# Shared-expert products with weights as the stationary operand, place products with swapped operands and fills, and two result tiles added by VectorE

**Profiler page.** The page is one execution under the profiler, slowest core; times in us unless marked ns, Lnnn a source line. Parts: engine busy times, 40 slices in busy tenths (PEclk is TensorE's granted clock), DMA queues, the critical chain, the costliest instruction groups (busy, mean ns, idle before and its releaser), DMA issues.

```text
span 343.7 us, 6120 instructions
## 1 busy us (share of the span) xinstructions
PE 302.0 (88%) x1590; PEld 242.3 (70%) x1590; DVE 230.6 (67%) x793; ACT 182.7 (53%) x544; POOL 120.5 (35%) x136
## 2 busy tenths in 40 slices
PE   1994758799979999999989448999999999989995
PEld 1783646598857777778767425688888778868874
DVE  4899998938363333333488577478888878778665
ACT  3768847582235545555166701477677467665310
POOL 1114233600344324434023001765552066656400
PEclk9998765999999999999999858799999999999999
DMA  8893000398322111112995100332221022222396
GB/s 246 258 414 147 0 0 3 97 389 325 114 71 77 46 42 52 63 63 69 381 435 218 61 0 9 101 103 83 76 82 44 0 76 80 93 93 78 98 375 216
DMA packets 15312, 44.51 MB, mean 129 GB/s; under 512 B 3120, under 2 KB 9520, under 8 KB 14640
## 3 DMA queue, kind: packets, MB, share of 16 engines
q1 hardware_dynamic: 9200, 30.67, 23.5%
q0 software_dynamic: 4608, 12.59, 11.6%
q10 hardware_dynamic: 1472, 0.87, 1.0%
HBM read 34.68 MB, written 9.44 MB: 128 GB/s over the span
## 4 chain that ended last, share of the span: by engine, by line
PE 70%; DVE 13%; DMA 6%; issue 3%; POOL 3%; ACT 2%; SPq 1%; DVEq 0%; ACTq 0%; POOLq 0%
PE bank L1437 55%; PE bank L1434 12%; DMA space<-results 3%; PE bank L1686 2%; DMA space<-in_ctxt 2%; PE bank L1757 1%; POOL xr L525 1%; DVE space L935 1%; DVE amq L889 1%; SPq L439 1%; DMA space<-ln_rows,token_i 1%; DVE space L973 1%; DVE stats L864 1%; DMA results<-space,result_i 1%; ACT ln L556 1%
## 5 line engine op out<-in xcount | busy, mean ns | idle before, releaser
L1437 PE MATMUL bank<-space 128*128 (+4 forms) x650 | 158.4, 384 | 2.8 <-DVE space L966 1.4
L1437 PEld LDWEIGHTS bank<-space 128*128 128x128 f32 (+1 forms) x650 | 109.8, 185 | 26.7 <-issue 2.8
L486 POOL DMA_INDIRECT space<-ln_rows,token_i x48 | 45.7, 952 | 79.1 <-PE bank L1434 30.1
L1272 DVE SCALAR_TENSOR_TENSOR space<-space,keep,bank 128x256 f32 x86 | 41.3, 480 | 40.1 <-PE bank L1437 24.3
L493 POOL DMA_INDIRECT results<-space,result_i x48 | 46.7, 973 | 54.7 <-DVE space L1272 54.4
L1434 PE MATMUL bank<-cst,space 128*128 128x128 f32 (+1 forms) x285 | 54.2, 286 | 13.2 <-DMA space<-in_ctxt 7.0
L1434 PEld LDWEIGHTS bank<-cst,space 128*128 128x128 f32 (+1 forms) x285 | 38.4, 147 | 25.6 <-issue 11.2
L704 ACT ACTIVATE space<-space 128x128 f32<-128x128 f32 x71 | 22.1, 311 | 39.9 <-DVE space L1292 39.9
L1292 DVE TENSOR_SCALAR space<-bank 128x256 f32<-128x256 f32 x71 | 30.2, 425 | 12.5 <-PE bank L1437 9.6
L661 ACT COPY space<-space 128x256 f32 x84 | 34.7, 413 | 0.1
L710 ACT COPY space<-bank 128x128 f32<-128x128 f32 (+1 forms) x86 | 24.8, 288 | 18.5 <-PE bank L1434 18.1
(11 more groups left out here) (201 smaller groups left out, 392.9 us busy)
## 6 DMA issues: line engine op xcount, KB each, us to landing
space<-in_w SPq DMA_DIRECT2D x1, 6528.0 KB, 20.3
space<-in_w SPq DMA_DIRECT2D x1, 6144.0 KB, 20.3
space<-results SPq DMA_DIRECT2D x8, 512.0 KB, 7.4
space<-in_gu SPq DMA_DIRECT2D x1, 3520.0 KB, 11.2
ln_rows<-ln SPq DMA_DIRECT2D x8, 256.0 KB, 10.8
space<-results SPq DMA_DIRECT2D x8, 256.0 KB, 4.9
space<-in_dn0a SPq DMA_DIRECT2D x1, 1408.0 KB, 14.2
xr<-in_x SPq DMA_DIRECT2D x4, 256.0 KB, 5.8
```

The lines of the kernel that those rows point to most:

```text
L486: nc.gpsimd.indirect_dma_start(xg[:, j % RING, :], None, ln_rows[f], bass.IndirectOffsetOnAxis(ap=token_i[:, j:j + 1], axis=0)).then_inc(i ...
L1272: nc.vector.scalar_tensor_tensor(out_tile, out_tile, keep[:, s:s + 1], bank[6 + s % 2][:, 0:D], ALU.mult, ALU.add).then_inc(t_y[f], 1)
L1437: return nc.tensor.matmul(dst, lhsT, rhs, start=start, stop=stop)
```

**Old kernel.**

- median of 3 runs: 345.95 us (344.57 to 347.55)
- profiled execution: 345.53 us, its span 343.7 us
- TensorE busy: 302.0 us (88%)
- VectorE busy: 230.6 us (67%)
- ScalarE busy: 182.7 us (53%)
- GpSimd busy: 120.5 us (35%)
- mean granted clock of TensorE: 0.943
- chain that ended last, by engine: TensorE 70%, VectorE 13%, DMA 6%, issue 3%, GpSimd 3%, ScalarE 2%

**Reference program.**

```python
# first layer: 8 experts, 2 chosen, plus a shared expert of 352 hidden units
gates = softmax(xf @ router_w.T)
topv, topi = lax.top_k(gates, 2)              # normalised to g
routed = sum_e((silu(xf @ wg_e) * (xf @ wu_e)) @ wd_e * g_e)
shared = (silu(xf @ sg) * (xf @ su)) @ sd
x = x + tanh(g_ffn[0]) * (routed + shared)
...
# second layer: attention, then 32 experts, 4 chosen, plus a shared expert of 128
scores = sqrt(softplus(flat @ router_w.T))
_, idx = lax.top_k(scores + expert_bias, 4)
out = sum_e(p_e * swiglu(clip(flat @ wg_e), clip(flat @ wu_e)) @ wd_e) + shared
x = x + tanh(g_ffn[1]) * out
```

**Modification.** There are three parts. In the first layer's shared expert, weights become the stationary operand and 256 tokens the moving one, so that the hidden units come out on the partitions; the turn and ScalarE's copy are gone, and VectorE writes hT itself. In the second layer the operands of the place products are swapped: the tile masks (64 columns) are stationary, the place masks (128 columns) move, and the result is copied by ScalarE and turned by TensorE; 8 and 24 products with zeros stand ahead of the slot products, and 12 instead of 10 behind them. In the first layer, tiles 0 and 1 are left out of `sum_results`: VectorE adds their shared outputs from PSUM and then their two result rows to the residual.

```diff
-BY_PE = [[(t, j) for t in range(NT) for j in range(2)],
+BY_PE = [[(t, j) for t in range(TPB, NT) for j in range(2)],
...
-WARM_TILES = 10
+WARM_TILES = 12
...
-        hT_bank, row_bank = bank[6], bank[7]
+        row_bank = bank[7]
+        columns_bank = bank[2][:, 0:P]
...
 ScalarE
-                nc.scalar.activation(sil[:, i % 2, :].rearrange("p (t w) -> p t w", t=TPB)[:, :, 0:hidden],
-                                     both[:, :, 0:hidden], ACT.Silu).then_inc(silu_done[f], 1)
+                nc.scalar.activation(sil[0:hidden, i % 2, 0:S], bank[4 + i % 2][0:hidden, 0:S], ACT.Silu
+                                     ).then_inc(silu_done[f], 1)
...
-            front_keep(F0, 0)
...
-                front_keep(F0, i)
...
+            act.wait_ge(columns_psum, 1)
+            nc.scalar.copy(columns, columns_bank[0:2 * F1.packed, :]).then_inc(columns_kept, 1)
             pairs(F1)
 VectorE
+                after(dve, down_done[f], i - 1)
+                nc.vector.tensor_tensor(hT[0:hidden, i % 2, :, :].rearrange("p t s -> p (t s)"), sil[0:hidden, i % 2, 0:S],
+                                        bank[4 + i % 2][0:hidden, S:2 * S], ALU.mult).then_inc(h_done[f], 1)
...
             def add_results(b):
-                dve.wait_ge(sums_psum[0], TPB * (b + 1))
+                if b == 0:
+                    dve.wait_ge(t_y_psum[0], F0.pairs + TPB)
+                    for t in range(TPB):
+                        last_added[t] = tick(nc.vector.scalar_tensor_tensor(xr[:, t, :], sum_of(0, t), gate[:, 2:3], xr[:, t, :],
+                                                                            ALU.mult, ALU.add))
+                    for j in range(F0.chosen):
+                        for t in range(TPB):
+                            dve.wait_ge(in_yk[0][t], 16)
+                            dve.wait_ge(dve_chain, last_added[t])
+                            ins = nc.vector.scalar_tensor_tensor(xr[:, t, :], yk[0][:, t, j, :], prob_g[:, j, t:t + 1],
+                                                                 xr[:, t, :], ALU.mult, ALU.add)
...
+                    return
 TensorE
+            def columns_of(g):
...
+                for t in range(NT):
+                    i = NT * g + t
+                    ins = mm(columns_bank[0:2 * m, :], both[:, :, i], at_pos[:, g, :, t], i == 0, i == n - 1)
...
+            def turn_columns():
+
+                m = F1.packed
+                pe.wait_ge(columns_kept, 1)
+                turn(row_bank[:, 0:2 * m], columns, ident[0:2 * m, 0:2 * m]).then_inc(rows_psum, 1)
...
-                for t in range(TPB):
+                for half in range(2):
                     for c in range(DC):
-                        at, tile = up_at(e) + c * 2 * hidden, P * (TPB * b + t)
-                        ins = mm(bank[4 + i % 2][:, D * t:D * t + 2 * hidden], lnT[:, c, tile:tile + P],
-                                 up[:, at:at + 2 * hidden], c == 0, c == DC - 1)
+                        at = up_at(e) + c * 2 * hidden + half * hidden
+                        ins = mm(bank[4 + i % 2][0:hidden, S * half:S * half + S], up[:, at:at + hidden],
+                                 lnT[:, c, S * b:S * b + S], c == 0, c == DC - 1)
...
-                for t in range(NT):
+                for t in range(0 if f else TPB, NT):
                     pe.wait_ge(in_yk[f][t], 16)
...
-            front_turn(F0, 0)
...
-                front_turn(F0, i)
+                front_down(F0, i, down_front)
                 if i + 2 < steps:
                     front_up(F0, i + 2, gu0_sb, F0.part_at)
...
-                front_down(F0, i, down_front)
...
+            keep_busy(8, 3)
             pe.wait_ge(softplus_ready, 2)
+            keep_busy(24, 3)
             place_choices(F1)
             keep_busy(WARM_TILES)
             for g in range(F1.chosen):
-                rows_of(F1, g)
+                columns_of(g)
+            turn_columns()
```

More of the change, by code:

```diff
@@ L264, in program @@
         part_flat = later(NT * E_MAX)
+        columns = later(P)[0:2 * F1.packed, :]
         above_flat = later(F1.chosen * NT * E_MAX, dt=BF16)
@@ L350, in program @@
         rows_psum = sem("rows_psum")
+        columns_psum = sem("columns_psum")
+        columns_kept = sem("columns_kept")
         tokens_known = sem("tokens_known")
@@ L364, in program @@
         h_done = per_ffn("h_done")
-        hT_psum = per_ffn("hT_psum")
-        hT_ready = per_ffn("hT_ready")
         down_done = per_ffn("down_done")
@@ L669, in front_silu @@
                 after(act, h_done[f], i - 1)
-                both = bank[4 + i % 2][:].rearrange("p (t w) -> p t w", t=TPB)
-                nc.scalar.activation(sil[:, i % 2, :].rearrange("p (t w) -> p t w", t=TPB)[:, :, 0:hidden],
-                                     both[:, :, 0:hidden], ACT.Silu).then_inc(silu_done[f], 1)
[L674 to L681, removed]
+                nc.scalar.activation(sil[0:hidden, i % 2, 0:S], bank[4 + i % 2][0:hidden, 0:S], ACT.Silu
+                                     ).then_inc(silu_done[f], 1)
             def pairs(F, tiles=None):
@@ L1309, in add_sums @@
             def add_sums(F, t, g):
-                dve.wait_ge(sums_psum[F.f], t + 1)
+                dve.wait_ge(sums_psum[F.f], t + 1 if F.f else t + 1 - TPB)
                 after(dve, dve_chain, last_added.get(t, 0))
@@ L1316, in add_results @@
             def add_results(b):
-                dve.wait_ge(sums_psum[0], TPB * (b + 1))
+                if b == 0:
[9 more added lines that the diff above has]
+                                                                 xr[:, t, :], ALU.mult, ALU.add)
+                            if j == 0:
+                                last_added[t] = tick(ins)
+                            else:
+                                ins.then_inc(x_done, 1)
+                    return
+                dve.wait_ge(sums_psum[0], TPB * b)
+                last_added.clear()
                 for t in range(TPB * b, TPB * b + TPB):
@@ L1363, in _ @@
             add_front(F0, 2, 2)
-            dve.wait_ge(hT_psum[0], len(F0.front_steps()))
             nc.vector.memset(hid[:, :, F0.hidden:], 0.0).then_inc(hid_padded, 1)
@@ L1628, in rows_of @@
                 rows = row_bank[:, 0:2 * m].rearrange("p (v m) -> p v m", v=2)
-                if F.f and g == 0:
-                    pe.wait_ge(placed, 1)
                 pe.wait_ge(at_ready[F.f], g + 1)
@@ L1636, in rows_of @@
                     ins.then_inc(rows_psum, 1)
+            def columns_of(g):
+                m, n = F1.packed, F1.chosen * NT
+                both = at_tile_flat[:, 0:2 * m * n].rearrange("p (w i) -> p w i", w=2 * m)
+                if g == 0:
+                    pe.wait_ge(placed, 1)
+                pe.wait_ge(at_ready[1], g + 1)
+                for t in range(NT):
+                    i = NT * g + t
+                    ins = mm(columns_bank[0:2 * m, :], both[:, :, i], at_pos[:, g, :, t], i == 0, i == n - 1)
+                if g == F1.chosen - 1:
+                    ins.then_inc(columns_psum, 1)
+            def turn_columns():
+                m = F1.packed
+                pe.wait_ge(columns_kept, 1)
+                turn(row_bank[:, 0:2 * m], columns, ident[0:2 * m, 0:2 * m]).then_inc(rows_psum, 1)
             def end_pairs(F):
@@ L1683, in front_down @@
                 hidden = F.parts[e]
-                pe.wait_ge(hT_ready[F.f], i + 1)
+                pe.wait_ge(h_done[F.f], i + 1)
                 for t in range(TPB):
```

**Outcome.** The edit cost 0.7% of the run time.

The changed kernel takes 348.46 us (median of 19 runs, 346.61 to 350.52) against 346.22 us (median of 19 runs, 344.57 to 348.02) for the kernel before. The ratio is 1.007, with a 95% interval of 1.005 to 1.009: it is slower by 2.2 us. The profiled execution took 346.61 us, its span 344.8 us, at a mean granted clock of 0.945.

A forecast was written before the change was run, and what follows sets the result against it. TensorE, or the chain feeding it, was taken to bound all three stretches; savings of 1.5 us (shared expert), 1.3 us (results) and 1.6 us (second-layer routing) sum to 4.4 us, giving 341.5 us, range 338.8 to 344.6.

The forecast's parts named there:

- Shared expert: First layer: turns (0.38 us a step) and ScalarE's copies go, one down product moves ahead of table work; 1.5 us saved.
- Result tiles on VectorE: First layer, results: VectorE adds two shared outputs in its idle time; statistics begin near 167.8 instead of 169.1, 1.3 us saved.
- Fills ahead of the slot products: Second layer, routing: fills keep the clock near full speed, so the slot products, 1.4 us before, lose 0.6 us.
- the rival by which they would run at the low clock: Second layer: 24 fills take over 8 us in a 7 us gap; with the front's gain lost, 346.5 us; no separate chance.
- Place products: Second layer, routing: 32 products (3.82 us) follow VectorE's masks more closely, 1.5 us sooner; copy and turn give 0.8 us back.
- A faster start of the pairs: Second layer, pairs behind the gather: about 0.3 us more saved.

**Why the prediction was wrong.**

The cause of the measured outcome is the swap of the place products. They became the longer part of the routing, 7.6 us instead of 3.8 us, and the copy and the turn behind them cost another 0.7 us: 4.5 us on the way to the gather that the second layer's pairs wait for. The other changes gave back 2.2 to 2.4 us in the trace, against 3.7 us forecast for them. With the old operand order put back and all else kept, the kernel took 343.97 us, 0.54% less than before (0.22% to 0.86%); with the swap alone in the kernel before it took 350.55 us, 1.29% more (0.9% to 1.69%).

Step by step:

- *Shared expert, forecast 1.5 us, measured 0.6 us.* The turns went, and a step fell from 2.8 us to 0.86 + 1.73 = 2.6 us, counted from start to start of its products. The forecast took a turn at the 0.38 us of its row, 3 us in eight steps. But in the kernel before the up products start at 83.12, 0.22 us behind the start of their turn at 82.90, so the eight turns were worth 8 x 0.22 = 1.8 us:

```profile
83.12 1.89 PE L1437 MATMUL bank<-space,lnT 128*128 128x256 f32 x8
```

Up to the last product for the pair tables only 0.4 us was gained, because a down product moved ahead of that work, as had been forecast. At the end two waits grew. The one for VectorE's addition, counted as fixed, went from 1.22 to 1.64 us. In front of the third gathered tile's turn, which the first pairs follow, TensorE stood still for 1.33 us; in the kernel before it was 0.26 us. The row of that turn (99.58) names ScalarE's copy, but that copy had run from 98.29 to 98.66. What lies between is mostly TensorE's load of the experts' numbers from the pair table, shown here in the kernel before and then in the changed one:

```profile
L401 PEldq TENSOR_LOAD <-pair_expert x1: 777/777/777, 100.2 to 100.2; - x1
L403 PEldq TENSOR_LOAD <-pair_expert x1: 780/780/780, 98.6 to 98.6; - x1
```

It takes 0.78 us in both, and the turn starts about 0.2 us after its end in both. Before, it ran mostly under the last down products, which started at 99.76 and took 1.13 us; now these come earlier and the load stands bare. So the term was oversized in the price of a turn and in two waits that grew when the work before them shrank or moved.

- *Result tiles on VectorE, forecast 1.3 us, measured 1.2 us.* The additions fit into VectorE's idle time as forecast. The next layer norm's statistics even started 1.9 us sooner, counted from the start of the first pairs, but the next batch's sum was waited for (0.76 us), and the normalisation got 1.2 us of it.
- *Fills ahead of the slot products, forecast 0.6 us, measured 0.5 us.* The 24 fills took 5.35 us at the full clock and held nothing up, so the rival by which they would run at the low clock and hold up the slot products did not come about. The slot products and the three small ones behind them start and end within 1.0 us instead of 1.6 us.
- *Place products, forecast 1.5 us sooner and 0.8 us given back, measured 3.8 us later and 0.7 us given back.* This is the step that failed, and it alone turns the sum. It had the swapped products follow VectorE's masks more closely and gave no price to moving 128 columns instead of 64. But in the kernel before the masks did not set the end: the last of them was done at 207.14 + 2.49 = 209.63, and the products, back to back, ended at 211.79. They already ran at the full clock, 1.00 in the window, so there was nothing for the fills to give them either.

```profile
207.14 2.49 DVE L1149 TENSOR_TENSOR space<-upto_b,pos_b 128x1024 bf16<-128x1024 bf16 x4
```

```profile
207.90:211.80 3.90, 3.83 (x33) 3.79 (x34) 2.59 (x11) 0.00 (x0) 0.00 (x0) 1.00 0.00 0
```

- What held them is the reading of the moving operand. Before, 32 products moved 64 columns each, 64 bytes apart, in 3.82 us: 3.82 / (32 x 64) = 1.87 ns a column. Swapped, 32 products moved 128 columns each, 16 bytes apart, in 7.58 us: 7.58 / (32 x 128) = 1.85 ns a column. The price of a column stayed and their number doubled. When VectorE wrote the same masks so that the 128 moving columns lay side by side, a product went through in 0.12 us, at most 0.94 ns a column, though the clock was 0.62, and the kernel took 346.14 us; when the stationary columns were put side by side instead, the products took 7.45 us and the kernel 349.13 us. A fill with 512 columns side by side takes 5.35 / 24 = 0.22 us, 0.44 ns a column at the full clock.
- For the old order a rival is that the stationary side, 128 columns 16 bytes apart, set the pace. A row of the kernel before speaks against it. The first layer's place products have the same stationary side and move 32 columns, 32 bytes apart; they take 1.19 / 16 = 0.07 us each at a granted clock of 1.00, where those with 64 moving columns take 0.12 us. No run put the 64 columns side by side.

```profile
87.66 1.19 PE L1437 MATMUL bank<-space 128*128 128x32 bf16 x16
```

- The Trainium skill's page "Advanced Engine Details and Errata", section "SBUF Cachelines", says that SBUF is read in lines of 16 bytes and that an access to a different line each time is penalised. The traces agree: both spacings, 16 and 64 bytes, put every column on a line of its own, and both cost 1.85 to 1.87 ns a column. The page "TensorE: Matmul & The Clock Gate" of the Trainium skill, section "Back-to-back issue gap", gives about 81 ns a product for a stream of weight loads and products with 128 moving columns. The 237 ns measured here with spaced columns and the 0.12 us with columns side by side differ from it, and the measurement decides.
- *A faster start of the pairs, forecast 0.3 us, measured nothing.* The clock behind the place products was 0.50 from 212 to 220, where it was 0.57 before.

What stays open: why a column on a line of its own costs 1.85 ns and not another figure, and what held the products at 0.12 us once their moving columns lay side by side. Their stationary columns were still 64 bytes apart; both operands side by side was not tried.

**What to carry to other kernels.**

Before swapping the operands of a small product, count the columns that will move and look at how far apart they lie: here a moving bf16 column 16 bytes from the next cost 1.85 ns at either clock, and one 64 bytes from the next 1.87 ns at the full clock, so that a swap from 64 to 128 moving columns doubled the time. Let the narrow operand move, or write the moving one in one piece, and price that on the engine that writes it (the masks went from 2.49 to 4.62 us). Before crediting fills with a faster clock, read the granted clock of the very stretch in which the work ran, not of the idle stretch ahead of it. Price a step from start to start, not by the length of a row, and ask what ran under the work that goes or moves: here a load of 0.78 us came to stand bare.

**What the runs showed of the hardware.**

Spaced moving columns set a pace that the clock did not change: 0.23 us a product from start to start at a granted clock of 1.00 and at 0.50. While these products ran with no idle time in the rows, the granted clock fell from 1.00 to 0.50. It did not fall at the same point in every kernel: with the swap alone in the kernel before it was still 1.00 up to 212 us, 3.8 us into the products, and they took the same 7.58 us.

With the 128 columns side by side a group of eight weight loads took 0.95 to 0.96 us whether the granted clock was 0.50, as over the second group, or 1.00, as over most of the last one. So at the full clock something other than the clock held these products, and no run shows what; 0.94 ns is an upper bound for such a column.

```profile
207.10:208.10 1.00, 1.00 (x9) 0.95 (x8) 1.00 (x1) 0.00 (x0) 0.00 (x0) 0.50 0.00 0
209.60:210.45 0.85, 0.85 (x8) 0.75 (x7) 0.64 (x6) 0.00 (x0) 0.00 (x0) 1.00 0.00 0
```

With 64 moving columns in the old order, the clock was 0.98 over the products and 0.50 right behind them. The products were over sooner, so this does not show that the old order keeps the clock up:

```profile
204.76:208.40 3.64, 3.64 (x32) 3.64 (x33) 2.52 (x11) 0.00 (x0) 0.00 (x0) 0.98 0.00 0
208.40:212.00 3.60, 3.57 (x13) 1.21 (x11) 1.90 (x10) 0.00 (x0) 1.99 (x2) 0.50 0.13 36
```

The same fills also left two different clocks from one kernel to the next. Over 192 to 204 us the changed kernel was granted 0.87, and with the old operand order, which differs from it only later, 1.00. The place products started at 204.74 and 204.76, so it cost nothing here: in both their first weight load waited for ScalarE's masks.
